# Cross-attention: maxima from two row halves of the matmul array, the context's normalisation on GpSimd, the residual in place

## The edit

The maxima come from a stack laid out anew. Before, each of the two matmuls of 512 keys contracted over rows 0 to 100 (high by high, high by low, low by high, ALiBi, mask). Now each contracts over 37 rows: the high parts of queries and keys, four ALiBi rows and the mask row; the low parts no longer enter the maxima. The first 512 keys use rows 0 to 36 of the stack, the second 512 rows 64 to 100, from a further tile `k_upper` for the keys, so that the two matmuls stand in different row halves of the array; each raises the semaphore itself. The scores contract over 108 rows of the new stack in place of 128, where the remaining low query rows lie in rows 39 to 63 and 101 to 107. The copies that build the stacks become 23 a period, from 16. The product of context and reciprocals goes from VectorE (slot 14) to GpSimd, after its adds of the fourth key tile. The residual is written into `x_sb` in place of a tile `y`, and the norm reads it there; the residual's wait for the earlier norm falls away with `y`.

```diff
...
 PROB_RING = 6
-MX_ROWS = 101
-TOP_ROW = 126
-EXT_ROW = 96
-MASK_ROW = 100
+EXTRA = 5
+MASK_EXTRA = 4
+EXT_ROW = 32
+LOW_ROW, LOW_ROWS = 39, 25
+TOP_ROW = 37
+UPPER = 64
+UPPER_EXT = 96
+REST_ROW = 101
+MX_ROWS = EXT_ROW + EXTRA
+ROWS = REST_ROW + DH - LOW_ROWS
 PIECES = {"T": 1, "K": 4, "Q": 4, "V": 4, "ext": 1, "den": 2, "out": 4}
...
         xT = sb("xT", [P, KT, S])
-        y = sb("y", [P, NT, D])
         q_hi = sb("q_hi", [P, 2, S], F32R)
...
         k = sb("k", [P, G, S2], F32R)
+        k_upper = sb("k_upper", [P, G, S], F32R)
         probs = sb("probs", [P, PROB_RING, 2, S])
...
         ADDS = 2 * (KVT - 2)
-        STACK_IN = 16 * (3 * HPG + 3 + 1)
+        STACK_IN = 16 * (4 * HPG + 5 + 2)
         TOP_IN = 16 * 2
...
             sp.dma_start(mask[:], A["mask"]).then_inc(mask_in, 16)
-            sp.dma_start(q[EXT_ROW:P].rearrange("p g j s -> p (g j s)").bitcast(F32), staged["q_ext"]).then_inc(ext_in, 16)
+            for row in (EXT_ROW, UPPER_EXT):
+                sp.dma_start(q[row:row + EXTRA].rearrange("p g j s -> p (g j s)").bitcast(F32), staged["q_ext"]).then_inc(ext_in, 16)
             for g in range(G):
-                sp.dma_start(k[EXT_ROW:P, g, :].bitcast(F32), staged["k_ext"]).then_inc(ext_in, 16)
+                sp.dma_start(k[EXT_ROW:EXT_ROW + MASK_EXTRA, g, :].bitcast(F32), staged["k_ext"][0:MASK_EXTRA]).then_inc(ext_in, 16)
+                sp.dma_start(k[TOP_ROW:TOP_ROW + 2, g, :].bitcast(F32), staged["k_ext"][2:4]).then_inc(ext_in, 16)
+                sp.dma_start(k[UPPER_EXT:UPPER_EXT + EXTRA, g, :].bitcast(F32), staged["k_ext"][4:4 + EXTRA]).then_inc(ext_in, 16)
+                sp.dma_start(k_upper[UPPER_EXT:UPPER_EXT + MASK_EXTRA, g, :].bitcast(F32), staged["k_ext"][0:MASK_EXTRA, S:S2]
+                             ).then_inc(ext_in, 16)
             sp.dma_start(wo[:], A["wo"].rearrange("(k p) n -> p k n", p=P)).then_inc(wo_in, 16)
...
             sp.wait_ge(mask_stored, 16)
-            sp.wait_ge(ext_in, 16 * (G + 1))
+            sp.wait_ge(ext_in, 16 * (4 * G + 2))
 
...
                 finished(sp, ("K", b, 1))
-                rows = slice(DH * g, DH * g + DH)
-                for r, part in enumerate((k_hi, k_lo, k_hi)):
-                    sp.dma_start(k[DH * r:DH * r + DH, g, :].bitcast(F32), part[rows, :].bitcast(F32)
+                first, split, last = DH * g, DH * g + LOW_ROWS, DH * g + DH
+                for row, part, start, end in ((0, k_hi, first, last), (LOW_ROW, k_hi, first, split), (UPPER, k_lo, first, last),
+                                              (REST_ROW, k_hi, split, last)):
+                    sp.dma_start(k[row:row + end - start, g, :].bitcast(F32), part[start:end, :].bitcast(F32)
                                  ).then_inc(stack_in[g], 16)
-                sp.dma_start(k[MASK_ROW:MASK_ROW + 1, g, :].bitcast(F32), mask_rows[b:b + 1, :]).then_inc(stack_in[g], 16)
+                sp.dma_start(k_upper[UPPER:UPPER + DH, g, :].bitcast(F32), k_hi[first:last, S:S2].bitcast(F32)
+                             ).then_inc(stack_in[g], 16)
+                row = EXT_ROW + MASK_EXTRA
+                sp.dma_start(k[row:row + 1, g, :].bitcast(F32), mask_rows[b:b + 1, :]).then_inc(stack_in[g], 16)
+                row = UPPER_EXT + MASK_EXTRA
+                sp.dma_start(k_upper[row:row + 1, g, :].bitcast(F32), mask_rows[b:b + 1, S:S2]).then_inc(stack_in[g], 16)
 
...
                 finished(sp, ("Q", i))
-                for r, part in enumerate((q_hi, q_hi, q_lo)):
-                    for j in range(HPG):
-                        sp.dma_start(q[DH * r:DH * r + DH, g, j, :].bitcast(F32),
-                                     part[DH * j:DH * j + DH, i % 2, :].bitcast(F32)).then_inc(stack_in[g], 16)
+                for j in range(HPG):
+                    first, split, last = DH * j, DH * j + LOW_ROWS, DH * j + DH
+                    for row, part, start, end in ((0, q_hi, first, last), (LOW_ROW, q_lo, first, split),
+                                                  (UPPER, q_hi, first, last), (REST_ROW, q_lo, split, last)):
+                        sp.dma_start(q[row:row + end - start, g, j, :].bitcast(F32),
+                                     part[start:end, i % 2, :].bitcast(F32)).then_inc(stack_in[g], 16)
 
...
 
+            def normalise(i):
+                pool.wait_ge(inverted, 3 * (i + 1))
+                pool.wait_ge(pv_taken, i + 1)
+                nc.gpsimd.tensor_tensor(context(i), context(i), rden[:], ALU.mult).then_inc(normalised, 1)
+
             for i in range(GROUPS):
...
                         nc.gpsimd.tensor_tensor(to, old, pair_tile(n), ALU.add).then_inc(summed, 1)
+                    if kt == 3 and i:
+                        normalise(i - 1)
                 if g == 1 and b:
                     spread(b - 1)
+            normalise(GROUPS - 1)
             spread(B - 1)
...
                 act.wait_ge(rstd_step, 4 * (b + 1))
-                nc.scalar.activation(x_sb[:, t * B + b, :], y[:, t, :], ACT.Identity, bias=shift[:, t:t + 1],
+                nc.scalar.activation(x_sb[:, t * B + b, :], x_sb[:, t * B + b, :], ACT.Identity, bias=shift[:, t:t + 1],
                                      scale=rstd[:, t:t + 1]).then_inc(x_ready, 1)
...
                     pe.wait_ge(mx_taken, seq - 1)
-                for c in range(2):
-                    n = nc.tensor.matmul(ps_mx[m % 2][:, c * S:(c + 1) * S], q[0:MX_ROWS, g, j, t * P:(t + 1) * P],
-                                         k[0:MX_ROWS, g, c * S:(c + 1) * S], start=True, stop=True)
-                n.then_inc(mx_done, 1)
+                for c, (row, keys) in enumerate(((0, k[0:MX_ROWS, g, 0:S]), (UPPER, k_upper[UPPER:UPPER + MX_ROWS, g, :]))):
+                    nc.tensor.matmul(ps_mx[m % 2][:, c * S:(c + 1) * S], q[row:row + MX_ROWS, g, j, t * P:(t + 1) * P],
+                                     keys, start=True, stop=True).then_inc(mx_done, 1)
 
...
                     pe.wait_ge(exp_done, n - 1)
-                nc.tensor.matmul(ps_s[n % 2][:], k[:, g, kt * P:(kt + 1) * P], q[:, g, j, :], start=True, stop=True).then_inc(s_done, 1)
+                nc.tensor.matmul(ps_s[n % 2][:], k[0:ROWS, g, kt * P:(kt + 1) * P], q[0:ROWS, g, j, :], start=True,
+                                 stop=True).then_inc(s_done, 1)
 
...
             def maxima(i, m):
-                dve.wait_ge(mx_done, UNITS * i + m + 1)
+                dve.wait_ge(mx_done, 2 * (UNITS * i + m + 1))
                 nc.vector.tensor_reduce(out=mx[:, i % 2, m:m + 1], in_=ps_mx[m % 2][:], axis=AX.X, op=ALU.max).then_inc(mx_taken, 1)
...
 
-            def normalise(i):
-                dve.wait_ge(inverted, 3 * (i + 1))
-                dve.wait_ge(pv_taken, i + 1)
-                nc.vector.tensor_tensor(context(i), context(i), rden[:], ALU.mult).then_inc(normalised, 1)
-
             def residual(job):
...
                 dve.wait_ge(job_done, JOB[job] + 1)
-                if b and t == 0:
-                    dve.wait_ge(x_ready, NT * b)
-                nc.vector.tensor_tensor(y[:, t, :], bank(job), x_sb[:, t * B + b, :], ALU.add).then_inc(job_split, 1)
+                y = x_sb[:, t * B + b, :]
+                nc.vector.tensor_tensor(y, bank(job), y, ALU.add).then_inc(job_split, 1)
                 dve.wait_ge(job_split, SPLIT[job] + 1)
-                nc.vector.bn_stats(stats[:, t, :], y[:, t, :]).then_inc(stats_ready, 1)
+                nc.vector.bn_stats(stats[:, t, :], y).then_inc(stats_ready, 1)
                 dve.wait_ge(stats_ready, NT * b + t + 1)
...
                         invert(i - 1, (8, 11, 14).index(s))
-                    if i and s == 14:
-                        normalise(i - 1)
                     for job in ending(i, s):
...
                 invert(GROUPS - 1, piece)
-            normalise(GROUPS - 1)
             for t in range(NT):
...
     slopes = ((2.0 ** (-8.0 / H)) ** _np.arange(1, H + 1)).astype(_np.float32)
-    q_ext = _np.zeros((P - EXT_ROW, H, S), _np.float32)
-    k_ext = _np.zeros((P - EXT_ROW, S2), _np.float32)
+    q_ext = _np.zeros((EXTRA, H, S), _np.float32)
+    k_ext = _np.zeros((4 + EXTRA, S2), _np.float32)
     of_query = parts(-slopes[:, None] * _np.arange(S, dtype=_np.float32))
...
         q_ext[2 + n] = of_query[n]
-    q_ext[MASK_ROW - EXT_ROW] = 1.0
+    q_ext[MASK_EXTRA] = 1.0
     k_ext[0:2] = _np.arange(S2)
     k_ext[2:4] = 1.0
-    k_ext[TOP_ROW - EXT_ROW:] = 1.0
     had = _np.ones((1, 1), _np.float32)
...
```

More of the change, by code:

```diff
@@ L1513 @@
         "wq": g["L0_xattn_Wq"], "wk": g["L0_xattn_Wk"], "wv": g["L0_xattn_Wv"], "wo": g["L0_xattn_Wo"],
-        "ident_b": _np.eye(P, dtype=bf16), "q_ext": q_ext.reshape(P - EXT_ROW, H * S), "k_ext": k_ext,
+        "ident_b": _np.eye(P, dtype=bf16), "q_ext": q_ext.reshape(EXTRA, H * S), "k_ext": k_ext,
     })
```

## The computation

```python
def _L0_xattn_ref(query, key, value, mask, Wq, Wk, Wv, Wo):      # key = value = ctx_2048
    b, q_len, d = query.shape                  # 4, 512, 512
    kv_len = key.shape[1]                      # 1024
    G = N_KV_HEADS                             # 4
    Hpg = N_Q_HEADS // G                       # 4
    dh = HEAD_DIM                              # 32
    Q = (query @ Wq).reshape(b, q_len, G, Hpg, dh)
    K = (key @ Wk).reshape(b, kv_len, G, dh)
    V = (value @ Wv).reshape(b, kv_len, G, dh)
    Q = Q / math.sqrt(dh)
    scores = jnp.einsum('bqghd,bkgd->bghqk', Q, K)
    rel = jnp.arange(kv_len, dtype=jnp.float32)[None, :] - jnp.arange(q_len, dtype=jnp.float32)[:, None]
    m = _alibi_slopes(N_Q_HEADS).reshape(1, G, Hpg, 1, 1)
    scores = scores + m * rel[None, None, None]
    scores = jnp.where(mask[:, None, None, None, :], scores, neg)
    w = jax.nn.softmax(scores, axis=-1)
    out = jnp.einsum('bghqk,bkgd->bqghd', w, V)
    return out.reshape(b, q_len, G * Hpg * dh) @ Wo

x = _layernorm(x + _L0_attn_ref(x, ...))
x = _layernorm(x + _L0_xattn_ref(x, ctx_2048, ctx_2048, mask_BxS2_bf1, ...))
x = _layernorm(x + _L0_ffn_ref(x, ...))
```

## Where the time went without the edit

| what | value |
|---|---|
| time, median of 3 runs | 1464.57 us (1458.22 to 1469.81) |
| profiled execution, own time | 1455.63 us |
| profiled execution, span | 1453.8 us |
| mean granted TensorE clock | 0.935 |
| PE (matmul) busy | 1211.6 us, 83% |
| PEld (weight load) busy | 605.7 us, 42% |
| DVE (VectorE) busy | 914.5 us, 63% |
| ACT (ScalarE) busy | 624.3 us, 43% |
| POOL (GpSimd) busy | 679.1 us, 47% |

### Profiler output for the unedited kernel

How to read it: one execution, slowest core, us unless ns; L and a number is a source line. 1 busy time by engine, 2 the same in 40 slices (tenths; PEclk the granted TensorE clock), 3 DMA queues, 4 the chain that set the end, 5 groups by cost and what they waited for, 6 DMA issues and landing times. The chain is left out here.

```text
span 1453.8 us, 15064 instructions
## 1 busy us (share of the span) xinstructions
PE 1211.6 (83%) x5378; PEld 605.7 (42%) x5410; DVE 914.5 (63%) x1086; ACT 624.3 (43%) x1050; POOL 679.1 (47%) x367
## 2 busy tenths in 40 slices
PE   5988888577889988998988998988547888888884
PEld 2434333234434443444434454433113455545553
DVE  0857596945666656667666676675136677767762
ACT  0243141410545544454544645446312565556544
POOL 1010011100667656865647756568602565556552
PEclk9999998878899999999999999999868999999997
DMA  8464253323111103002020110000031000000000
GB/s 319 156 259 145 81 172 130 115 70 100 58 40 35 41 21 91 23 22 56 16 77 23 35 44 22 12 23 1 1 125 53 8 8 16 15 15 8 16 15 23
DMA packets 43736, 90.53 MB, mean 62 GB/s; under 512 B 6328, under 2 KB 22588, under 8 KB 43088
## 3 DMA queue, kind: packets, MB, share of 16 engines
q1 hardware_dynamic: 33904, 53.88, 12.8%
q0 software_dynamic: 6048, 32.25, 6.1%
q10 hardware_dynamic: 3712, 3.48, 0.7%
HBM read 59.15 MB, written 12.47 MB: 49 GB/s over the span
## 5 line engine op out<-in xcount | busy, mean ns | idle before, releaser
L754 ACT ACTIVATE c_probs<-c_ps_s 128x512 f32<-128x512 f32 x512 | 294.9, 599 | 278.9 <-PE c_ps_s L860 267.3
L928 DVE TENSOR_REDUCE c_mx<-c_ps_mx 128x1 f32<-128x1024 f32 x256 | 306.2, 1215 | 167.0 <-PE c_ps_mx L849 165.4
L706 POOL TENSOR_TENSOR c_acc<-c_acc,c_probs 128x1024 f32<-128x1024 f32 x160 | 377.8, 2394 | 58.4 <-ACT c_probs L754 57.8
L860 PE MATMUL c_ps_s<-c_q,c_k 128*128 128x512 f32 x512 | 274.7, 561 | 23.8 <-ACT c_probs L754 16.4
L849 PE MATMUL c_ps_mx<-c_k,c_q 101*128 101x512 f32 x512 | 175.2, 425 | 43.8 <-DVE c_mx L928 34.4
L278 PE MATMUL a_ps_qkv<-a_w_qkv,a_xT 128*128 128x512 f32 x384 | 176.7, 621 | 16.3 <-DMA a_xT<-in_xT_t 8.3
L860 PEld LDWEIGHTS c_ps_s<-c_q,c_k 128*128 128x128 f32 x512 | 96.3, 194 | 195.4 <-ACT c_probs L754 132.4
L706 POOL TENSOR_TENSOR c_acc<-c_probs 128x1024 f32<-128x1024 f32 x32 | 75.4, 2379 | 208.6 <-PE c_ps_job L827 150.1
L873 PE MATMUL c_ps_pv<-c_probs,c_v 128*32 128x512 f32 x1024 | 138.0, 611 | 1.8 <-ACT c_probs L754 1.8
L849 PEld LDWEIGHTS c_ps_mx<-c_k,c_q 101*128 101x128 f32 x512 | 100.8, 202 | 86.1 <-DVE c_mx L928 45.5
L278 PEld LDWEIGHTS a_ps_qkv<-a_w_qkv,a_xT 128*128 128x128 f32 x384 | 76.5, 201 | 112.6 <-issue 94.6
(11 more groups left out here) (155 smaller groups left out, 1768.9 us busy)
## 6 DMA issues: line engine op xcount, KB each, us to landing
a_w_raw<-in_w_ffn POOLq DMA_DIRECT2D x32, 768.0 KB, 6.3
ctxT<-in_ctxT SPq DMA_DIRECT2D x4, 2048.0 KB, 9.6
c_q<-c_q_hi SPq DMA_DIRECT2D x128, 64.0 KB
w_quantized<-a_w_ints POOLq DMA_DIRECT2D x18, 384.0 KB, 2.8
c_k<-c_k_hi SPq DMA_DIRECT2D x32, 128.0 KB
c_q<-c_q_lo SPq DMA_DIRECT2D x64, 64.0 KB
out<-f_res SPq DMA_DIRECT2D x16, 256.0 KB, 2.0
a_w_qkv<-in_w_qkv SPq DMA_DIRECT2D x3, 1024.0 KB, 11.6
```

What stands on the lines that cost most here:

```text
L706: nc.gpsimd.tensor_tensor(to, old, pair_tile(n), ALU.add).then_inc(summed, 1)
L754: nc.scalar.activation(exp_tile(n), ps_s[n % 2][:], ACT.Exp).then_inc(exp_done, 1)
L860: nc.tensor.matmul(ps_s[n % 2][:], k[:, g, kt * P:(kt + 1) * P], q[:, g, j, :], start=True, stop=True).then_inc(s_done, 1)
L928: nc.vector.tensor_reduce(out=mx[:, i % 2, m:m + 1], in_=ps_mx[m % 2][:], axis=AX.X, op=ALU.max).then_inc(mx_taken, 1)
```

## Measured

New time over old: 1.0121, so slower.

The change made the kernel slower: 1485.81 us in the median (1474.08 to 1500.86), against 1467.19 us before; the ratio is 1.0121, with a 95% interval of 1.0061 to 1.0181. Ratios here compare only executions outside a kernel's slower state; medians take in all executions. The profiled execution has a span of 1478.9 us, against 1453.8 us before.

What follows compares the result with a forecast made beforehand. The prediction took the matmul engine to set the pace in the cross-attention: 1464.6 us, less 55 for the product's move and 30 for the maxima, gives 1380 us, between 1330 and 1428; chance of faster by over 1% 0.89.

Steps and rivals of the forecast that it cites:

- the maxima in two row halves: Cross-attention maxima: overlapping streams but separate weight loads save 0 to 0.27 us a pair; 0.12 us taken for 256 pairs, 30 us.
- The product on GpSimd: Cross-attention: taking the product of context and reciprocals off VectorE ends eight stalls of the matmul engine; 55 us back.
- clock term: Matmul engine after each stall: 6.4 us at granted clock 0.55 loses about 2.9 us, together 23 us to win back.
- the eight stalls: Matmul engine waiting while VectorE, busy with the product, drains no maxima: 31.5 us of idle time in the stretch.
- GpSimd has room for it: GpSimd idles 10.7 us a period for the denominators; a period some 5 us shorter plus the product's 1.2 us fits.
- The seven extra small stack copies cost nothing on the path: Building the stacks in cross-attention: seven more small copies a period were claimed to cost 0 us on the path.
- The other side: Strongest way to a slower kernel: costlier matmul pairs and a longer GpSimd chain, about 1525 us; chance of slower 0.06.
- an array that runs empty between half and full matmuls: Matmul engine at the maxima: draining between half-array and full-array matmuls costs half of a pair's 0.67 us more, 86 us.
- a longer GpSimd chain: GpSimd in cross-attention: its longer work holds up the denominators and eats 30 of the 55 us won.

## Looking back

### Why the prediction was wrong

The forecast was 1380 us and the kernel took 1485.81 us, 106 us more. **The main cause: the maxima in two row halves, forecast to give 30 us back, cost about 34 us instead, and the small copies that build the new stack, booked as free, cost 37 us; together they took more than the 50 us that the product's move gave.** With the product moved alone the kernel took 1415.31 us; with the change's number of copies added to that, in the old layout, 1452.15 us; with everything, 1485.81 us. By the medians, then, 64 of the 106 us belong to the maxima, 37 to the copies and 4 to the product. By the ratios to the kernel before, 0.9721, 0.9894 and 1.0121, the product gave 41 us and the two later steps cost 25 and 33 us; the intervals do not overlap. The last step also holds the scores over 108 rows, which made no clear difference when they were put back to 128 (1480.56 us), and a second semaphore signal for each pair and the residual in place, which were not tried alone; the trace shows no engine waiting for the residual.

**The product on GpSimd (55 us back): right in kind, its clock term too large.** It gave 50.6 us by the medians and 41 us by the ratio, and the scores' stretch of the profiled execution (from the first to the last matmul of the cross-attention's scores) is 39 us shorter (622.9 us, 662.2 us before). There the idle time fell by 29 us (from 53.6 to 24.6 us), where 31.5 us were forecast, and the work at the lower clock from 38 to 15 us, which at half rate is worth some 11 us, where 23 us were forecast. The forecast gave each of the eight stalls the 6.4 us at the lower clock of the one it showed; the trace has 0 to 5.7 us of work at that clock behind them. On VectorE eight of the sixteen products took 5.4 to 6.0 us and ended about half a microsecond after the last of a run of GpSimd's adds; the shortest product took 691 ns. On GpSimd it takes 1279 ns. The Trainium skill, GPSIMD Engine Reference, section 1 (Specifications), says that GpSimd and VectorE contend for their SBUF interfaces when a VectorE instruction has two SBUF inputs. The trace agrees: the reciprocals beside it, with one SBUF input, stay at 1168 to 1219 ns.

**GpSimd has room for it: right.** GpSimd still idles 144.6 us for the denominators over 15 periods with the product alone, 9.6 us a period.

**"The seven extra small stack copies cost nothing on the path": this step failed.** In the profiled executions the copies cost 37.0 us (spans of 1452.7 and 1415.7 us), 14.5 us of it before the first scores and 22.2 us in the scores' stretch. They are on the path in two places.

- At the start nothing else is there to do. 18 copies in place of 5 and a wait for all of them (10.0 us on the transfers' queue) put the first stack copy at 337.90 us, 330.82 us before; the first stack's 23 copies then take from there to 353.38 us to issue, 15.5 us, where 16 took 10.8 us. The first maxima waited 20.26 us in place of 9.44 us.
- In the first period of a batch the list of transfers also holds the 2 MB load of the next context. It waits its turn behind the query copies and slid towards the end of the period, from 24.3 to 35.1 us behind the period's first scores in the first batch and from 26.3 to 29.9 us in the other two; there the maxima are copied into the stack for the next period's first scores. Those two 8 KB copies are issued from another queue, and still landed in up to 7.6 us where 2.1 us is the median. The matmul engine stood still for 5.71, 4.75 and 4.84 us (before, once, for 3.99 us), and then ran at half clock. Moving only this load back to the middle of the period took the changed kernel from 1485.81 to 1458.01 us. The Trainium skill, DMA: Bandwidth & Descriptors, section "Issuing engines are not separate DMA queues", says that transfers from different engines run on the same 16 DMA engines and interleave; the late rows agree with that.

The prediction called the copies small and did not look at the transfers' list: most entries take 0.5 to 0.75 us of the queue, and what stands last in the list moves with every entry.

**The maxima in two row halves (30 us back): the overlap was right, the term had the wrong sign.** The forecast took its saving from a pair's busy time, 0.67 us. But the records of neighbouring matmuls overlap: the step from a pair to a following tile of scores was 0.47 us before, and it is 0.43 us with the halves, so 0.04 us was won there, where 0.12 us was forecast. The two weight loads and the two matmuls of a pair do run at the same time. But before, the pair's weights were loaded behind the scores. Below, the matmul and weight-load timelines of the kernel with the product moved alone, and then of the changed kernel, both from scores through a pair to the next scores:

```profile
709.62 0.50 PE L868 MATMUL c_ps_s<-c_q,c_k 128*128 128x512 f32 x1
709.96 0.63 PE L857 MATMUL c_ps_mx<-c_k,c_q 101*128 101x512 f32 x2
710.43 0.40 PE L868 MATMUL c_ps_s<-c_q,c_k 128*128 128x512 f32 x1
...
709.73 0.43 PEld L857 LDWEIGHTS c_ps_mx<-c_k,c_q 101*128 101x128 f32 x2
```

```profile
414.96 0.50 PE L886 MATMUL c_ps_s<-c_q,c_k 108*128 108x512 f32 x1
415.39 0.50 PE L876 MATMUL c_ps_mx<-c_k,c_q 37*128 37x512 f32 x1
415.39 0.50 PE L876 MATMUL c_ps_mx<-c_k_upper,c_q 37*128 37x512 f32 x1
415.82 0.50 PE L886 MATMUL c_ps_s<-c_q,c_k 108*128 108x512 f32 x1
...
415.39 0.18 PEld L876 LDWEIGHTS c_ps_mx<-c_k,c_q 37*128 37x128 f32 x1 [0.25 <-issue]
415.39 0.18 PEld L876 LDWEIGHTS c_ps_mx<-c_k_upper,c_q 37*128 37x128 f32 x1
```

In the first the load begins at 709.73 us, 0.23 us ahead of its matmul: scores and pair take 0.34 + 0.47 = 0.81 us. In the second it begins with the matmul: 0.43 + 0.43 = 0.86 us. What the halves save by running together, the loads that no longer hide cost again. How the balance falls depends on what follows the pair. With a query projection's two matmuls behind it, the matmul timelines of the same two kernels are:

```profile
380.58 0.80 PE L868 MATMUL c_ps_s<-c_q,c_k 128*128 128x512 f32 x1
381.22 0.63 PE L857 MATMUL c_ps_mx<-c_k,c_q 101*128 101x512 f32 x2
381.69 1.02 PE L811 MATMUL c_ps_job<-c_xT,wq 128*128 128x512 f32 x2
382.14 0.79 PE L868 MATMUL c_ps_s<-c_q,c_k 128*128 128x512 f32 x1
```

```profile
406.75 0.79 PE L886 MATMUL c_ps_s<-c_q,c_k 108*128 108x512 f32 x1
407.47 0.50 PE L876 MATMUL c_ps_mx<-c_k,c_q 37*128 37x512 f32 x1
407.48 0.49 PE L876 MATMUL c_ps_mx<-c_k_upper,c_q 37*128 37x512 f32 x1
407.90 1.12 PE L830 MATMUL c_ps_job<-c_xT,wq 128*128 128x512 f32 x2
408.47 0.80 PE L886 MATMUL c_ps_s<-c_q,c_k 108*128 108x512 f32 x1
```

Such a slot took 1.56 us and takes 1.72 us. In the median of such slots at the full clock the step from the scores to the pair grew from 0.63 to 0.73 us and the one between the two projection matmuls from 0.43 to 0.53 us; only the step out of the pair shrank, from 0.46 to 0.43 us. With the denominators' matmuls behind the pair a slot became shorter, 1.85 us from 1.90 us. So the steps cost something where projections stand beside the pairs: three periods without a longer wait take 0.6 to 1.2 us more than with the old layout and the same copies (37.5 against 36.9 us, 42.4 against 41.4 us, 44.3 against 43.1 us), and the one period that has sixteen pairs and no projections takes no more (31.7 against 31.8 us). The Trainium skill, TensorEngine Tiling (Array Packing), section "Key Properties", says that a change of tiling mode drains the engine, while tiles load and multiply in parallel within a mode; both halves of that agree with these rows. Scores over all 128 rows instead of 108 changed nothing in these steps, and with both matmuls in one half a pair's step grew from 0.43 to 0.66 us and the kernel to 1581.28 us.

**The clock came on top.** The forecast counted stalls at half clock only as something won. In the scores' stretch the matmul engine works for 67 us at the lower level with the full change, for 29 us with the old maxima and the same number of copies, and for 15 us with the product moved alone; at half rate that costs 34, 15 and 7 us. From the old maxima to the full change the stretch grew by 25.5 us (645.1 to 670.6 us) in the profiled executions: by this estimate 19 us of it came through the clock and 9 us through the steps, and 3 us less were idle. The other executions agree on the clock: its mean over the kernel is 0.900 to 0.921 in each with the full change, 0.930 to 0.935 with the old maxima and the same copies.

**The other side.** As the way to a slower kernel the prediction named an array that runs empty between half and full matmuls, at 0.33 us a pair or 86 us, and a longer GpSimd chain. The first is real but far smaller, 0.05 us for a pair alone and 0.16 us beside a projection, some 9 us in all; the second did not happen.

### What to carry to other kernels

Count the entries of a transfer list, not their bytes, and look at what stands last in it: splitting copies moves every later load, and a large load that slides next to a small transfer on the path costs the wait and the clock after it. Price two matmuls in row halves by the step to what follows them and not by their busy time: here each pair stood between full-array matmuls, its weight loads no longer hid behind them, and the overlap bought that back only where no projection stood beside the pair. When a change has several parts, price the safe one alone first: here it was worth about 3%, and the rest hid it.

### What the hardware showed

- After the first two waits the clock came back later in the kernel with row halves, at the same places and with the engine working without a gap: 0.51 from 386.1 to 406.0 us and 0.50 for 18.4 us from 431.4 us; with the old maxima and the same copies 0.57 for 6.0 us and 0.59 for 6.2 us; with both matmuls in one row half 0.50 for 43.0 us. After the two later waits (4.75 and 4.84 us) the difference is small: the lower level lasted 7.9 and 7.8 us with row halves, 6.2 us twice with the old maxima. Which property of these matmuls does it is not settled.
- With the context load in the middle of the period the clock also fell after waits of only 0.67 and 0.70 us for the maxima's rows, and stayed at 0.53 for 16.0 us (from 510 us) and at 0.52 for 19.5 us (from 684 us). In the change's own trace waits of 0.64, 0.67 and 0.70 us (at 522, 696 and 871 us) were followed by no fall, so the wait alone does not decide it.
- The size of a copy did not set the time that it held its queue: in the change 50 KB and 14 KB copies of the low query rows took 0.74 us in the median, 64 KB copies of the high rows 0.52 us.
